# Layer-1 attention takes keys and queries ahead of values in the round that brings new weights, and layer-2 experts take VectorE's opening norms ahead of low parts

## The chip, the cores and the metric

The kernel runs on 1 core of one Trainium2 chip. The metric is the device time of one execution in microseconds. Five engines work side by side, each through its own queue in the order of the program: PE (TensorE: matmuls and transposes), DVE (VectorE), ACT (ScalarE), POOL (GpSimd) and SP, which here only issues DMAs. They wait for each other through semaphores.

## The reference, cut to what matters

Four layers, each attention and then a feed-forward part, on `x` of 8 batches x 256 tokens x 256 features in float32. Two of the eight parts are touched. The attention of layer 1 (16 heads of 64, so two halves of 8 heads):

```python
q = _split_heads(xn @ Wq)
kv = xn @ Wkv
k = _split_heads(kv[..., :INNER])
v = _split_heads(kv[..., INNER:])
mem = _split_heads(memories @ Wm)          # memories: the context, 256 tokens
k = jnp.concatenate([k, mem], axis=2)
v = jnp.concatenate([v, mem], axis=2)
attn = jax.nn.softmax(jnp.einsum('bhid,bhjd->bhij', q, k) * scale, axis=-1)
out = jnp.einsum('bhij,bhjd->bhid', attn, v)      # then out @ Wo + bo
```

and the feed-forward part of layer 2, a shared expert and seven routed ones, of which each token takes two:

```python
shared_out = _expert(x, sg, su, sd)       # silu(x @ g.T) * (x @ u.T), then @ d
logits = x @ wr.T + rb
scores, idx = jax.lax.top_k(jax.nn.softmax(logits, axis=-1), TOP_K)
```

## The kernel before, in words

Matrix products keep float32 accuracy by splitting each factor into a high part, which ACT rounds off on its way out of PSUM, and a low part, the rest, which DVE (or POOL, where the source lies in SBUF) subtracts. A product is then three matmuls (L142, L143, L144), high by high, high by low and low by high.

**Layer-1 attention** (`stage_l1_attention`) runs 16 rounds: 8 batches with the first half of the heads, then the same 8 batches with the second half. A round has 8 units `U` (4 pairs of heads x 2 tiles of 128 tokens). PE's queue is one loop over `U`: at an even `U` the values product of the last two units (`values`, L1356), then `turn(U)` (transposes of the probabilities, L1341), `scores(U + 3)` (L1332) and one or two *jobs*. A job makes something for the next round: `("kx", m)` keys and `("q", m)` queries of two pairs of heads from the tokens, `("v", 0)` and `("v", 1)` values from the tokens, `("v", 2)` and `("v", 3)` values from the context, `("km", m)` the context's keys (transposes of `mem`, L1299, where `mem` is POOL's copy of the two context value jobs, `keep_mem`, L996), and `("out", t)` the output product of the round before (L133). The table `SLOTS` says which job stands at which unit: key `(u, 0)` or `(u, 1)`, the second in PSUM bank 7 and the first in bank 6, which `values` uses too. ACT and DVE take each job out of its bank in the places that the same table gives them (`high_job`, `low_job`), so a later `values` or job in that bank waits for DVE's low part (`wait_kept`). An output job is read by DVE alone, in two operations (L1066, L1068).

A job waits for its inputs:

```python
pe.wait_ge(w_ready, half * MR + (MR if kind == "v" else 2 * m + 2))
...
    pe.wait_ge(ctx_ready if m // TPB else x_ready, r + 1)
```

`w_ready` counts slices of weights (MR = 4 of them for a half), each loaded by SP, rounded by ACT (L1182) and subtracted by DVE (L1076). Values need all four slices of the half, kx 0 and q 0 the first two. The slices of the second half come in round 7, the one that works on batch 7 and prepares round 8: two at unit 55 and two at unit 56, the latter only loaded once the former have left the two stage buffers. `x_ready` counts the split tokens of a round: ACT's high part (L1195) and POOL's low part (L989, `low_tokens`), in the first unit of the round. POOL's queue in a round is one softmax scaling per unit (`normalize`, L1001), with `low_tokens` in the first unit, `keep_mem` in the third and `low_context` in the sixth.

**Layer-2 experts** (tiles named `f_`) open with a layer norm of 16 token tiles in four groups `g` of four. For each group DVE takes statistics (L2045, L2049, L2052), POOL the power (L1990), DVE applies it (`normalize`, L2058), PE transposes (`turn_tokens`, L2279), ACT keeps the high part (L2224) and DVE the low one (`low_xnT`, L2066). PE then makes the router's logits from 64 matmuls of 16 columns, 16 to a group (`router`, printed as L133), and between these steps the first products of the shared expert for tiles 0 and 1 (`project_in`, 18 matmuls each). When all logits are there DVE chooses experts (`choose`), PE ranks them (`ranks`, queued behind `project_in(1)` and `turn_h(0)`), DVE computes where each token goes (`route`, which ends in `f_dest`, L2129), and POOL scatters the tokens to HBM with 32 indirect DMAs (L2019). The routed experts' first tile is read back from there (L1978). Meanwhile PE works on the shared expert's tiles.

Every engine's order is written out by hand in both parts.

Of the kernel before, what the change touches and what calls it, by code (L numbers as in the profile page):

```python
# [15 lines left out]
B, S, D = 8, 256, 256  # L16
# [838 lines left out]
def stage_l1_attention(nc, sh, d):  # L855

    with ExitStack() as ctx:
        def sb(name, shape, dt=F32):
# [18 lines left out]
        q, k = sb("q", [P, 2, MR, S], F32R), sb("k", [P, 2, MR, SK], F32R)  # L877
        v, mem = sb("v", [P, 2, KC, HR, P], F32R), sb("mem", [P, TPB, HR * DH1])
# [16 lines left out]
        SCORES_AFTER = {5: 0, 6: 1, 8: 2}  # L895
        SLOTS = {(0, 1): ("v", 2), (1, 0): ("v", 3), (1, 1): ("kx", 0), (2, 1): ("q", 0), (3, 0): ("km", 0), (3, 1): ("out", 0),
                 (4, 1): ("v", 0), (5, 0): ("v", 1), (5, 1): ("q", 1), (6, 1): ("kx", 1), (7, 0): ("km", 1), (7, 1): ("out", 1)}
        NORM_AT, MEM_AT, CONTEXT_AT, TOKENS_AT = 0, 2, 5, 0
        NEW_WEIGHTS = (B - 1) * NU

# [9 lines left out]
            plan(kind, n, 0, 6 + i % 2)  # L910
        for U in range(UNITS):
            i, u = divmod(U, NU)
            for late in range(2):
                if (u, late) in SLOTS:
                    kind, n = SLOTS[u, late]
                    r = i - 1 if kind == "out" else i + 1
                    if r < ROUNDS and (r >= 0 or i + 2 < B):
                        plan(kind, n, r, 6 + late, (U, late))
# [982 lines left out]
def l2_experts(nc, sh, d, ex):  # L1901

    with ExitStack() as ctx:
# [130 lines left out]
        def _(dve):  # L2034
# [7 lines left out]
            def statistics(g):  # L2042
                at = g % 2 * LN
                for t in range(LN):
                    ins = dve.bn_stats(sh.bn6[:, at + t, :], x_tile(sh, g * LN + t))  # L2045
                ins.then_inc(stats, 1)
                dve.wait_ge(stats, 2 * g + 1)
                for t in range(LN):
                    ins = dve.bn_aggr(sh.mv[:, at + t, :], sh.bn6[:, at + t, :])  # L2049
                ins.then_inc(stats, 1)  # L2050
                dve.wait_ge(stats, 2 * g + 2)
                dve.tensor_scalar(sh.var[:, at:at + LN], sh.mv[:, at:at + LN, 1], LN_EPS, None, ALU.add).then_inc(stats_ready, 1)  # L2052

            def normalize(g):
                at = g % 2 * LN
                dve.wait_ge(rstd_ready, g + 1)
                for t in range(LN):
                    ins = dve.tensor_scalar(xn[:, g * LN + t], x_tile(sh, g * LN + t), sh.mv[:, at + t, 0:1], sh.rstd[:, at + t:at + t + 1],  # L2058
                                            ALU.subtract, ALU.mult)
                ins.then_inc(xn_ready, 1)  # L2060

            def low_xnT(g):
                for c in range(KD):
                    cols = slice(g * LN * P, (g + 1) * LN * P)
                    dve.wait_ge(xnT_high, g * KD + c + 1)
                    dve.tensor_tensor(xnT[:, 1, c, cols], xnT_p[g % 2][c], xnT[:, 0, c, cols].bitcast(F32), ALU.subtract).then_inc(xnT_kept, 1)  # L2066
# [118 lines left out]
            statistics(0)  # L2185
            statistics(1)
            normalize(0)
            low_xnT(0)
            statistics(2)
            normalize(1)  # L2190
            split_router()
            low_xnT(1)
            statistics(3)
            normalize(2)
            low_xnT(2)
            normalize(3)
            masks()
            gate(0)
            low_xnT(3)
            choose()  # L2200
            gate(1)
            route()
# [69 lines left out]
        def _(pe):  # L2272
# [103 lines left out]
            turn_tokens(1)  # L2376
            project_in(0)
            turn_tokens(2)
            router(0)
            router(1)  # L2380
            turn_tokens(3)
            router(2)
            router(3)
            project_in(1)
# [871 lines left out]
```

## Time and profile before

| | us |
|---|---|
| runs before (3) | 2351.98 median, 2351.94 to 2353.64 |
| profiled execution, its own time | 2354.38 |
| its span | 2352.7 |
| PE busy | 2034.8 (86%) |
| DVE busy | 1495.6 (64%) |
| ACT busy | 1127.8 (48%) |
| POOL busy | 885.0 (38%) |
| TensorE clock granted, mean | 0.934 |

Times within the trace are counted from the start of the span. The table's shares are means over eight parts that have different limits, so they say little on any one place. The granted clock is the share of full speed at which TensorE was allowed to run: 1.00 is 2.4 GHz and 0.50 is 1.2 GHz. In the timeline a matmul's end is modelled and overlaps the next, so the distance between starts is what PE takes for it.

### The profile page before, as it was taken

The numbers are of one execution on the slowest core, as the hardware profiler recorded it, in microseconds if no ns is written. First come the engines' busy times: TensorE is split into PE (matmuls) and PEld (weight loads), VectorE is DVE, ScalarE is ACT, GpSimd is POOL, SyncE is SP. The second block draws the span as 40 slices with busy tenths as digits, with TensorE's granted clock in tenths as the row PEclk, the third lists the DMA queues.
The fourth block names the chain that finished last, engine by engine and source line by source line (L and its number), as shares of the span: only waits on it lengthen the run. The fifth ranks groups of instructions, "written<-read, shape, count | busy, mean of one in ns | idle before, by whom it ended". The sixth has DMA issues, their size and how long they took to land. (4 is left out here: it accounts for less than half of the span.)

```text
span 2352.7 us, 37315 instructions
## 1 busy us (share of the span) xinstructions
PE 2034.8 (86%) x12733; PEld 1713.4 (73%) x12740; DVE 1495.6 (64%) x3461; ACT 1127.8 (48%) x2473; POOL 885.0 (38%) x709
## 2 busy tenths in 40 slices
PE   5889967569999899999879998968999995995995
PEld 5788854357777677777659787767999994874784
DVE  6988877557888877777637114754444445564565
ACT  4777746446767667777620553322333331121442
POOL 5666534344454444544400000005224524220762
PEclk9999989889999999999979999979999997887998
DMA  5010000110000000000027001112122314311324
GB/s 191 15 62 15 6 1 1 53 35 9 6 6 10 23 5 10 6 6 5 1 80 249 22 0 64 53 39 82 67 79 95 135 34 112 133 45 38 104 86 146
DMA packets 52572, 125.28 MB, mean 53 GB/s; under 512 B 13028, under 2 KB 28525, under 8 KB 49078
## 3 DMA queue, kind: packets, MB, share of 16 engines
q1 hardware_dynamic: 35222, 95.02, 11.8%
q0 software_dynamic: 6816, 18.62, 2.5%
q10 hardware_dynamic: 10368, 9.44, 1.3%
q8 instruction: 102, 1.67, 0.3%
q14 instruction: 64, 0.52, 0.1%
HBM read 99.59 MB, written 23.48 MB: 52 GB/s over the span
## 5 line engine op out<-in xcount | busy, mean ns | idle before, releaser
L1001 POOL TENSOR_TENSOR c_probs<-c_probs,c_rsums 128x1024 f32<-128x1024 f32 x128 | 242.3, 1894 | 260.6 <-DVE c_rsums L1087 260.6
L1091 DVE TENSOR_TENSOR c_probsT<-bank,c_probsT 128x1024 fp32r<-128x1024 f32 x128 | 156.2, 1220 | 138.7 <-ACT c_probsT L1207 138.5
L1202 ACT ACTIVATE c_probs<-bank,c_negmax 128x512 f32<-128x512 f32 x256 | 174.4, 684 | 45.0 <-DVE c_negmax L1083 44.3
L118 POOL TENSOR_TENSOR rstd<-var,minus_half 128x2 f32<-128x2 f32 (+1 forms) x40 | 32.4, 810 | 424.7 <-DVE var L106 424.1
L1207 ACT ACTIVATE c_probsT<-bank 128x1024 fp32r<-128x1024 f32 x128 | 131.3, 1026 | 84.1 <-PE bank L1341 84.1
L408 POOL TENSOR_TENSOR a_probs<-a_probs,a_rsums 128x1024 f32<-128x1024 f32 x64 | 121.7, 1902 | 119.7 <-DVE a_rsums L479 119.7
L1083 DVE TENSOR_REDUCE c_negmax<-bank 128x2 f32<-128x1024 f32 x128 | 156.1, 1220 | 3.0 <-PE bank L1332 1.1
L1356 PE MATMUL bank<-c_probsT,c_v 128*128 128x256 f32 x1024 | 142.3, 293 | 9.7 <-DVE c_probsT L1091 3.8
L1341 PE MATMUL bank<-ident,c_probs 128*128 128x128 f32 x1024 | 137.2, 278 | 15.2 <-POOL c_probs L1001 8.0
L1356 PEld LDWEIGHTS bank<-c_probsT,c_v 128*128 128x128 f32 x1024 | 130.4, 195 | 20.4 <-issue 11.9
L1341 PEld LDWEIGHTS bank<-ident,c_probs 128*128 128x128 f32 x1024 | 114.6, 142 | 32.7 <-issue 20.2
L577 ACT ACTIVATE a_probs<-a_sm,a_negmax 128x256 f32<-128x256 f32 x256 | 126.4, 497 | 0.0
L1332 PE MATMUL bank<-c_k,c_q 64*128 64x512 f32 x768 | 124.8, 430 | 1.5 <-DVE c_k L1050 1.5
L2146 DVE TENSOR_TENSOR f_h<-bank,f_act_out 128x512 f32<-128x512 f32 x54 | 37.3, 691 | 102.4 <-PE bank L144 102.4
L2357 PE MATMUL bank<-f_w_split,f_hT 128*128 (+1 forms) x324 | 95.4, 294 | 2.3 <-DVE f_hT L2159 2.3
L671 PE MATMUL bank<-ident,a_probs 128*128 128x128 f32 x512 | 71.0, 284 | 29.9 <-POOL a_probs L408 21.4
L471 DVE CUSTOM_DVE_ANT_0 a_sm<-bank,a_lowered 128x256 f32<-128x256 f32 x256 | 92.7, 419 | 3.3 <-PE bank L657 3.3
L584 ACT ACTIVATE a_probsT<-bank 128x1024 fp32r<-128x1024 f32 x64 | 65.7, 1026 | 60.1 <-PE bank L671 59.0
L483 DVE TENSOR_TENSOR a_probsT<-bank,a_probsT 128x1024 fp32r<-128x1024 f32 x64 | 78.0, 1219 | 24.8 <-ACT a_probsT L584 24.5
L142 PE MATMUL bank<-f_w_split,f_xT 128*128 x228 | 88.5, 388 | 0.0
L671 PEld LDWEIGHTS bank<-ident,a_probs 128*128 128x128 f32 x512 | 59.4, 145 | 36.5 <-POOL a_probs L408 31.6
L143 PE MATMUL bank<-f_w_split,f_xT 128*128 x228 | 85.4, 375 | 0.0
(507 smaller groups left out, 6045.2 us busy)
## 6 DMA issues: line engine op xcount, KB each, us to landing
f_w_stage<-in_L_w SPq DMA_DIRECT2D x9, 2176.0 KB, 8.2
d_pieces<-in_L_tw SPq DMA_DIRECT2D x32, 512.0 KB, 4.8
h_w_stage<-in_L_w SPq DMA_DIRECT2D x8, 1024.0 KB, 6.3
x_sorted<-zero SPq DMA_DIRECT2D x1, 4864.0 KB, 21.1
y_sorted<-f_y ACTq DMA_DIRECT2D x38, 128.0 KB, 1.7
f_xs<-x_sorted ACTq DMA_DIRECT2D x34, 128.0 KB, 2.0
c_w_stage<-in_L_w SPq DMA_DIRECT2D x8, 512.0 KB, 4.2
c_ctxT<-in_ctxT SPq DMA_DIRECT2D x16, 256.0 KB, 2.8
```

Of the source, the lines that this page charges most:

```text
L408: pool.tensor_tensor(both, both, rsums[:, U % 4].rearrange("p a t -> p (a t)").unsqueeze(2).to_broadcast([P, 2 * TPB, S]), ALU.mult).then_ ...
L577: act.activation(probs[:, U % NB, a, t], sm[:, U % 3, a, t], ACT.Exp, bias=negmax[:, U % 4, a, t:t + 1], accum_out=sums[:, U % 4, a, t:t + ...
L671: ins = pe.transpose(turned_p[:, a, at:at + P], probs[:, U % NB, a, t, c * P:(c + 1) * P], sh.ident[:])
L1001: pool.tensor_tensor(probs[:, U % NB], probs[:, U % NB], rsums[:, U % 4].unsqueeze(2).to_broadcast([P, 2, SK]), ALU.mult)\
L1083: dve.tensor_reduce(negmax[:, U % 4], s_p[U % 2], AX.X, ALU.max, negate=True).then_inc(max_ready, 1)
L1091: dve.tensor_tensor(probsT[:, :, 1, U % TPB], turned_p, probsT[:, :, 0, U % TPB].bitcast(F32), ALU.subtract)\
L1202: act.activation(probs[:, U % NB, par], s_p[U % 2][:, par], ACT.Exp, bias=negmax[:, U % 4, par:par + 1], accum_out=sums[:, U % 4, par:par ...
L1207: act.activation(probsT[:, :, 0, U % TPB], turned_p, ACT.Copy).then_inc(probsT_high, 1)
L1332: ins = pe.matmul(s_p[U % 2][:, par], q[rows, a, m, t * P:(t + 1) * P], k[rows, b, m], start=(n == 0), stop=(n == 2))
L1341: ins = pe.transpose(turned_p[:, par, c * P:(c + 1) * P], probs[:, U % NB, par, c * P:(c + 1) * P], sh.ident[:])
L1356: ins = pe.matmul(values_p[:, par * S:(par + 1) * S], v[:, i % 2, kt, 2 * m + par], probsT[:, par, hl, :, kt * P:(kt + 1) * P], start=(kt ...
L2357: pe.matmul(out, high, w_out(n, c, 0), start=(c == 0), stop=False)
```

## The change

Two independent edits. In attention a second table, `TURN_SLOTS`, is used for the jobs of round 7 alone (`i == B - 1`). It puts kx 0 and q 0 where the two context value jobs stood and those where kx 0 and q 0 stood, and lets the output job and km 0 change places within unit 3. In the experts, DVE's list and PE's list are re-ordered; no operation is added or removed in either.

```diff
+        TURN_SLOTS = {(0, 1): ("kx", 0), (1, 0): ("q", 0), (1, 1): ("v", 2), (2, 1): ("v", 3), (3, 0): ("out", 0), (3, 1): ("km", 0),
+                      (4, 1): ("v", 0), (5, 0): ("v", 1), (5, 1): ("q", 1), (6, 1): ("kx", 1), (7, 0): ("km", 1), (7, 1): ("out", 1)}
...
+            slots = TURN_SLOTS if i == B - 1 else SLOTS
...
@@ VectorE, layer-2 experts
             normalize(0)
+            normalize(1)
+            statistics(2)
             low_xnT(0)
-            statistics(2)
-            normalize(1)
+            normalize(2)
+            statistics(3)
+            low_xnT(1)
+            normalize(3)
             split_router()
-            low_xnT(1)
-            statistics(3)
-            normalize(2)
             low_xnT(2)
-            normalize(3)
-            masks()
             gate(0)
             low_xnT(3)
+            masks()
             choose()
@@ TensorE, layer-2 experts
             turn_tokens(2)
+            turn_tokens(3)
             router(0)
             router(1)
-            turn_tokens(3)
             router(2)
             router(3)
             project_in(1)
```

DVE's queue in round 7 of attention, from the second pair of new weight slices on. `c_v`, `c_k` and `c_q` are the low parts of jobs, `c_probsT` that of the turned probabilities, `c_negmax` the row maxima, `c_rsums` the inverse sums and `c_attT` the sum of two halves of an output. Before:

```order
L1076 TENSOR_TENSOR c_w_split<-c_w_stage,c_w_split 128x8x128 x2
L1087 RECIPROCAL c_rsums<-c_sums 128x2
L1048 TENSOR_TENSOR c_v<-bank,c_v 128x4x128
L1091 TENSOR_TENSOR c_probsT<-bank,c_probsT 128x2x512
L1048 TENSOR_TENSOR c_v<-bank,c_v 128x4x128
L1083 TENSOR_REDUCE c_negmax<-bank 128x2
L1087 RECIPROCAL c_rsums<-c_sums 128x2
L1050 TENSOR_TENSOR c_k<-bank,c_k 128x2x256
L1091 TENSOR_TENSOR c_probsT<-bank,c_probsT 128x2x512
```

With the change, at the same place (line numbers are 3 higher):

```order
L1079 TENSOR_TENSOR c_w_split<-c_w_stage,c_w_split 128x8x128 x2
L1090 RECIPROCAL c_rsums<-c_sums 128x2
L1053 TENSOR_TENSOR c_k<-bank,c_k 128x2x256
L1094 TENSOR_TENSOR c_probsT<-bank,c_probsT 128x2x512
L1046 SCALAR_TENSOR_TENSOR c_q<-bank,c_q 128x512
L1086 TENSOR_REDUCE c_negmax<-bank 128x2
L1090 RECIPROCAL c_rsums<-c_sums 128x2
L1051 TENSOR_TENSOR c_v<-bank,c_v 128x4x128
L1094 TENSOR_TENSOR c_probsT<-bank,c_probsT 128x2x512
L1101 TENSOR_TENSOR c_attT<-bank,c_other 64x256 x2
L1086 TENSOR_REDUCE c_negmax<-bank 128x2
L1090 RECIPROCAL c_rsums<-c_sums 128x2
```

The first value job's low part has moved behind a key and a query job's; the second stands a further unit later. ACT's high parts move in the same way. POOL's queue and SP's are the same in both kernels.

PE's queue in the opening of the layer-2 experts, behind `project_in(0)`. Before:

```order
L144 MATMUL bank<-f_w_split,f_xnT 128x384
L2279 MATMUL bank<-ident,f_xn 128x128 x8
L133 MATMUL bank<-f_wr_split,f_xnT 128x16 x32
L2279 MATMUL bank<-ident,f_xn 128x128 x8
L133 MATMUL bank<-f_wr_split,f_xnT 128x16 x32
L142 MATMUL bank<-f_w_split,f_xnT 128x512
```

With the change:

```order
L143 MATMUL bank<-f_w_split,f_xnT 128x384
L144 MATMUL bank<-f_w_split,f_xnT 128x384
L2282 MATMUL bank<-ident,f_xn 128x128 x16
L133 MATMUL bank<-f_wr_split,f_xnT 128x16 x64
L142 MATMUL bank<-f_w_split,f_xnT 128x512
```

The fourth group's transposes now stand ahead of all router matmuls, which follow each other without a break.

DVE's queue in the same opening, from the second group's statistics on (`f_xn` is a group's norm applied, `f_xnT` two low parts of a group). Before:

```order
L2052 TENSOR_SCALAR var<-mv 128x4
L2058 TENSOR_SCALAR f_xn<-X,mv,rstd 128x256 x4
L2066 TENSOR_TENSOR f_xnT<-bank,f_xnT 128x512 x2
L2045 BN_STATS bn<-X 128x6 x4
L2049 BN_AGGR mv<-bn 128x2 x4
L2052 TENSOR_SCALAR var<-mv 128x4
L2058 TENSOR_SCALAR f_xn<-X,mv,rstd 128x256 x4
L2070 CAST f_wr_split<-f_wr 128x2x8
L2072 TENSOR_TENSOR f_wr_split<-f_wr,f_wr_split 128x2x8
L2066 TENSOR_TENSOR f_xnT<-bank,f_xnT 128x512 x2
```

With the change:

```order
L2055 TENSOR_SCALAR var<-mv 128x4
L2061 TENSOR_SCALAR f_xn<-X,mv,rstd 128x256 x8
L2048 BN_STATS bn<-X 128x6 x4
L2052 BN_AGGR mv<-bn 128x2 x4
L2055 TENSOR_SCALAR var<-mv 128x4
L2069 TENSOR_TENSOR f_xnT<-bank,f_xnT 128x512 x2
L2061 TENSOR_SCALAR f_xn<-X,mv,rstd 128x256 x4
L2048 BN_STATS bn<-X 128x6 x4
L2052 BN_AGGR mv<-bn 128x2 x4
L2055 TENSOR_SCALAR var<-mv 128x4
L2069 TENSOR_TENSOR f_xnT<-bank,f_xnT 128x512 x2
```

Groups 0 and 1 are normed back to back, and each group's statistics and norm now stand ahead of the low part of a group two before it.

## Rows read from the trace of the kernel before

**Rows 1.** Who waited for whom, TensorE, 790 to 850 us: total, times, longest.

```profile
PE bank L142 <- issue: 7.3, 1, 7.3
```

**Rows 2.** Timeline, turn into round 7: start, duration, operation, idle before and releaser.

```profile
808.90 2.15 PE L1356 MATMUL bank<-c_probsT,c_v 128*128 128x256 f32 x16
...
814.52 1.28 POOL L989 TENSOR_TENSOR c_x_split<-c_xnT,c_x_split 128x512 fp32r<-128x512 f32 x1 [0.32 <-ACT c_x_split L1195]
...
817.69 2.36 DVE L1076 TENSOR_TENSOR c_w_split<-c_w_stage,c_w_split 128x1024 fp32r<-128x1024 f32 x2
819.97 0.16 DVE L1087 RECIPROCAL c_rsums<-c_sums 128x2 f32<-128x2 f32 x1
...
820.15 0.77 PE L142 MATMUL bank<-c_w_split,c_ctx_split 128*128 128x512 f32 x1 [7.33 <-issue]
...
829.33 2.14 PE L1356 MATMUL bank<-c_probsT,c_v 128*128 128x256 f32 x16
```

**Rows 3.** Timeline, TensorE, an undisturbed round: first job, second job, values.

```profile
904.97 0.50 PE L142 MATMUL bank<-c_w_split,c_ctx_split 128*128 128x512 f32 x1
...
908.50 0.50 PE L142 MATMUL bank<-c_w_split,c_ctx_split 128*128 128x512 f32 x1
...
911.67 2.14 PE L1356 MATMUL bank<-c_probsT,c_v 128*128 128x256 f32 x16
```

**Rows 4.** Windows: length, busy PE, PEld, DVE, ACT, POOL, granted clock, DMA.

```profile
814.00:816.00 2.00, 0.00 (x0) 0.00 (x0) 1.97 (x4) 1.50 (x2) 1.48 (x2) 0.93 0.90 314
...
824.00:826.00 2.00, 2.00 (x10) 1.18 (x8) 0.56 (x2) 1.21 (x2) 0.00 (x0) 0.51 0.00 0
```

**Rows 5.** Timeline, VectorE and GpSimd in the middle of round 7.

```profile
830.30 0.67 DVE L1050 TENSOR_TENSOR c_k<-bank,c_k 128x512 fp32r<-128x512 f32 x1
...
832.32 2.54 POOL L996 TENSOR_TENSOR c_mem<-c_v 128x512 f32<-128x512 f32 x2
...
833.45 1.23 DVE L1091 TENSOR_TENSOR c_probsT<-bank,c_probsT 128x1024 fp32r<-128x1024 f32 x1 [2.47 <-ACT c_probsT L1207]
...
840.77 1.90 DVE L1068 TENSOR_TENSOR X<-X,c_bo 128x256 f32<-128x256 f32 x1
```

**Rows 6.** Timeline, opening of the layer-2 experts, VectorE and GpSimd.

```profile
1560.72 1.38 DVE L2058 TENSOR_SCALAR f_xn<-X,mv,rstd 128x256 f32<-128x256 f32 x4
...
1560.89 1.24 POOL L1990 TENSOR_TENSOR rstd<-var,minus_half 128x4 f32<-128x4 f32 x1 [0.91 <-DVE var L2052]
...
1565.39 1.40 DVE L2045 BATCH_NORM_STATS2 bn<-X 128x6 f32<-128x256 f32 x4
...
1567.32 1.38 DVE L2058 TENSOR_SCALAR f_xn<-X,mv,rstd 128x256 f32<-128x256 f32 x4
...
1576.96 1.29 DVE L2066 TENSOR_TENSOR f_xnT<-bank,f_xnT 128x512 fp32r<-128x512 f32 x2 [1.68 <-ACT f_xnT L2224]
```

**Rows 7.** Timeline, opening of the layer-2 experts, TensorE.

```profile
1562.15 1.97 PE L2279 MATMUL bank<-ident,f_xn 128*128 128x128 f32 x8 [8.54 <-DVE f_xn L2058]
1568.74 1.97 PE L2279 MATMUL bank<-ident,f_xn 128*128 128x128 f32 x8 [4.63 <-DVE f_xn L2058]
1570.37 0.78 PE L142 MATMUL bank<-f_w_split,f_xnT 128*128 128x512 f32 x1
...
1576.49 3.72 PE L133 MATMUL bank<-f_wr_split,f_xnT 128*128 128x16 f32 x32
1580.06 1.77 PE L2279 MATMUL bank<-ident,f_xn 128*128 128x128 f32 x8
1581.48 6.98 PE L133 MATMUL bank<-f_wr_split,f_xnT 128*128 128x16 f32 x32
1588.31 0.77 PE L142 MATMUL bank<-f_w_split,f_xnT 128*128 128x512 f32 x1
```

**Rows 8.** Timeline, where the routing ends: GpSimd, TensorE.

```profile
1600.86 1.21 POOL L2019 DMA_INDIRECT x_sorted<-f_xn,f_dest  x1 [25.53 <-DVE f_dest L2129]
...
1644.84 0.69 PE L2301 MATMUL bank<-ident,f_xs 128*128 128x128 f32 x2 [7.13 <-DMA f_xs<-x_sorted]
```

More of the change, by code:

```diff
@@ L912, in stage_l1_attention @@
             i, u = divmod(U, NU)
+            slots = TURN_SLOTS if i == B - 1 else SLOTS
             for late in range(2):
-                if (u, late) in SLOTS:
-                    kind, n = SLOTS[u, late]
+                if (u, late) in slots:
+                    kind, n = slots[u, late]
                     r = i - 1 if kind == "out" else i + 1
```

## The prediction

> **What bounds the kernel now.** I read the page first: TensorE is busy for 86% of the span, VectorE for 64%. That is a mean over eight parts, so for each edit I went to the stretch that it touches: first who waited for whom, then the timeline of every engine around the longest wait, then short windows for the granted clock. The middle of layer-1 attention is TensorE's: in an undisturbed round two jobs with the turn and the scores between them, up to the next values product, take 911.67 - 904.97 = 6.70 us with no gap [rows 3]. Only the turn into round 7 is not so. TensorE stands still for 7.33 us there, the one long wait of that stretch [rows 1], and starts the first context value job at 820.15, just after VectorE has subtracted the last two weight slices (817.69 + 2.36 = 820.05) [rows 2]. The reader should see that the releaser named "issue" is no cause: the end of the slices is. From there to the next values product TensorE needs 829.33 - 820.15 = 9.18 us [rows 2] instead of 6.70, because the clock went from 1.00 to 0.50 at about 815.7, after some 2.9 us of standing still, and came back only at about 826 [rows 4]. So round 7 loses 7.33 + 2.48 = 9.8 us.
>
> The layer-2 experts open with a chain, not with a full engine. TensorE waits 4.63 us for the second group's norm [rows 7], which VectorE puts behind the first group's low part and the third group's statistics (1565.39 to 1567.3) [rows 6]. The 64 router matmuls end at 1588.31 [rows 7]; 32 of them take 3.57 us (1576.49 to 1580.06) at full clock and the other 32 take 6.83 us (1581.48 to 1588.31), at half. From them hangs the choice, the ranks, `f_dest`, and the 32 scatters: GpSimd was idle for 25.53 us until `f_dest` came, and TensorE later waits 7.13 us for the first scattered tile [rows 8]. So the end of the logits sets this stretch, and TensorE's own tiles have 7 us to spare.
>
> **Attention, step by step.** All engines do the same until 812.8. Then TensorE meets kx 0, which needs two slices of the new half, there since about 812, and the split tokens of round 8. These are ready at 814.52 + 1.28 = 815.80 [rows 2]; no step ahead of them is moved. The wait began at 820.15 - 7.33 = 812.82 and becomes 815.85 - 812.82 = 3.0 us.
>
> At full clock kx 0, turn, scores, q 0, and v 2 end 6.70 us later, at 822.55 [rows 3]. v 2 needs all slices, 820.05, and stands at about 820.8, so it waits for nothing: what covers the late slices is kx 0 to q 0. VectorE is the other limit. Its queue is unchanged up to the inverse at 819.97 [rows 2]; behind that stand kx 0's low part (0.67, started at 820.1), the turned probabilities (1.22) and q 0's low part, which I take as kx 0's (0.67) [rows 5]: with overlaps of 0.1 each 822.5, and the values product needs bank 6 free of q 0. I take 822.65. Against 829.33 that is **6.7 us** earlier.
>
> Off this goes the clock. It had fallen at 815.7 [rows 4], before 815.85, so I expect TensorE to start kx 0 at half speed. Bounds: nothing if it stays at full, 2.48 if it stays low as long as before. Since TensorE now works without a break from 815.85, where before it stood idle for a further 4.3, I take 1.5. Left: 5.2.
>
> Off goes also what the new order does behind it. The context's second value job moves from unit 57 to unit 58 and GpSimd copies both (2.54 for the two [rows 5]) ahead of unit 60's scaling; km 0 now follows the output job instead of going before it. VectorE's low part of v 3 lands near 7.5 to 8.2 us behind the start of the values product, GpSimd's last copy (half of 2.54) 1.3 later, at 9.5, and TensorE asks for it at 9.2: 0.3 us. The output job's two additions come a unit earlier, ahead of the row maxima of unit 62, with L1068's 1.90 [rows 5] in a place where VectorE had room for less; I work that through to 0.7 us of wait at unit 61's turn. Together **1.0 us**, bounds 0 and 2 (each twice as long). By a row of this trace L1068 is 1.90 for 256 columns [rows 5], far above what a 512-column low part takes from PSUM (0.67), and the 0.7 rests on its staying so. The Trainium skill, page "SBUF — State Buffer", section "Who interferes with whom", has a reason: a VectorE instruction with two SBUF inputs and a GpSimd one that reads SBUF exclude each other, and the second to issue waits. By that rule the addition would be short if it came first, with GpSimd's scaling held up instead; the sum would be 0.7 better or the same. I go by the row.
>
> Attention: 5.2 - 1.0 = **4.2 us** gained, bounds 6.7 - 0 - 0 = 6.7 and 6.7 - 2.5 - 2.0 = 2.2. It passes to the end in full, as the rounds behind are TensorE's and alike.
>
> **Experts, step by step.** The first group's norm ends at 1560.72 + 1.38 = 1562.1; the second's power is ready at 1560.89 + 1.24 = 1562.13 [rows 6], so the second norm ends at 1563.6 instead of 1568.7. TensorE turns group 0 from 1562.15 and group 1 right behind (1.63 to 1.77 each at half clock [rows 7]), to 1565.6. Meanwhile VectorE does the third statistics (1565.39 to 1567.3 before: 2.0 with its last step [rows 6]), 1563.6 to 1565.6, and group 0's low part (1.29), to 1566.9. `project_in(0)` starts at 1566.95, not 1570.37. With the turn behind it it took 1576.49 - 1570.37 = 6.12 us [rows 7]; so 1573.1. The fourth norm: third 1566.95 to 1568.3, fourth statistics to 1570.3, low part to 1571.6, fourth norm to 1573.0, each by the durations of [rows 6], just in time. The fourth turn takes 0.8 at full clock, so the routers start at **1573.9**, and cost 3.57 + 6.83 = 10.4 as before if the clock falls after the same length of narrow matmuls: 1584.3 against 1588.31, **4.0 us** gained. The parts: 2.6 from the earlier start (1576.49 to 1573.9) and 1.4 because the fourth turn (1580.06 to 1581.48 [rows 7]) has left the chain's slow half. `masks` costs nothing: it lies on VectorE while the routers run.
>
> Bounds. Should `project_in(0)` run wholly at half clock, it takes some 1.7 more (12 matmuls at 0.43 and 6 at 0.32 by starts in the trace, 7.0 against 5.3): 2.3 gained. Should the clock stay up through the routers, 32 x (0.213 - 0.112) = 3.3 more: 7.3 gained. Behind the logits all is as before, GpSimd's chain moves as a whole, and TensorE's spare 7.1 us covers its own tiles.
>
> **Sum.** 4.2 + 4.0 = 8.2 us. The profiled execution took 2354.38 with a span of 2352.7, so it would be 2346.2; the median of the runs shown lies 2.4 lower, at 2351.98, which gives **2343.8**. Bounds: 2351.98 - 6.7 - 7.3 = 2338.0 and 2351.98 - 2.2 - 2.3 = 2347.5.
>
> **Rivals.** *The clock is kind in both places*: kx 0 starts at full speed or soon gets it, and the narrow routers keep it longer. For it: the fall before came at the very end of a 2.9 us pause, and the runs of narrow matmuls fell only after 3.6 us. Against: at the same pause it did fall. Time 2351.98 - 6 - 6.5 = 2339.5.
>
> *Half of it is eaten*: either GpSimd's copies and VectorE's earlier output additions cost what attention wins, so that only 4.0 stays (2348.0), or the scatters are not bound by `f_dest`, so that only 4.2 stays (2347.8). Against the second: the 25.53 us of idle that `f_dest` ended, and 7.13 us of wait on the scattered tile [rows 8]. For the first: that chain is my longest.
>
> *The change does nothing that is seen*: it would need both of these; 2352.
>
> *Slower*: in attention GpSimd's copy of the context values stands ahead of unit 60's scaling, and v 3's low part now reaches it a unit later. By my times GpSimd ends that scaling 11.35 us behind the start of the values product and TensorE asks for it at 12.3. From 1.0 us of further lateness on TensorE waits one for one, and because the maxima of later units hang on VectorE behind it, up to three units (some 5 us each) could be paid. It decides at 1.0 + 8.2 + 4.7 = 14 us late; paid in full: 2351.98 - 8.2 + 15 = 2358.8. Against: nothing in the rows makes v 3 later than a unit.
>
> **How the numbers follow.** A measurement of this kernel can tell about 0.2%, 4.7 us, from no change, so "faster" ends at 2347.3. Forecast 0.58, kind clock 0.15, half eaten 0.18, nothing 0.05, slower 0.04. Faster: the first two and a third of the half eaten, 0.79; the same 0.17; slower 0.04. The range goes from 2339.0 to 2349.0: it leaves out part of the kind clock and the last two cases.
>
> **What would show it.** In the trace of the changed kernel: TensorE's wait at the turn into round 7 is near 3.0 us and ends with GpSimd's L992 (L989 now); the values product that stood at 829.33 stands near 824; a short wait at km 0 and at the turn of unit 61; no wait at v 2. In the experts the second group's turn starts at about 1.8 us behind the first instead of 6.6, `project_in(0)` waits for the first group's low part, the routers form one block of about 10.4 us with a fall of the clock inside, and the first scatter comes 4 us sooner relative to the first turn. I am wrong if TensorE's first wait is much over 3 us, if v 2 or the values product waits for VectorE by more than a microsecond, if the clock falls sooner in the routers' block, or if a wait of several microseconds shows up at unit 60 or 61.

## The result, and the profile after

The changed kernel takes 2335.61 us, the median of 7 runs (2331.57 to 2338.27); the kernel before, timed beside it, 2351.94 (7 runs, 2340.35 to 2356.78). The ratio is 0.9942 with a 95% interval of 0.9926 to 0.9958: 13.6 us faster, between 9.9 and 17.4. The forecast was a gain of 8.2 us, to 2343.8; that gain lies below the interval, so the real one is larger than worked out.

The profiled execution took 2338.27 us with a span of 2336.6. The first part of its page, busy time, share and instructions of each engine:

```profile
PE 2030.9 (87%) x12740; PEld 1709.7 (73%) x12740; DVE 1497.2 (64%) x3461; ACT 1128.5 (48%) x2473; POOL 885.1 (38%) x709
```

The busy share says no more than before: the kernel changed at two turns, and these have to be read.

**The turn into round 7.** The timeline of the kernel after, TensorE first, then the GpSimd and VectorE rows that it depends on; it answers to [rows 2].

```profile
810.27 2.15 PE L1359 MATMUL bank<-c_probsT,c_v 128*128 128x256 f32 x16
...
817.31 0.55 PE L142 MATMUL bank<-c_x_split,c_w_split 128*128 128x256 f32 x1 [3.12 <-POOL c_x_split L992]
...
825.26 2.14 PE L1359 MATMUL bank<-c_probsT,c_v 128*128 128x256 f32 x16
...
834.92 0.63 PE L1302 MATMUL bank<-ident,c_mem 128*128 128x128 f32 x4 [0.29 <-POOL c_mem L999]
...
841.84 1.06 PE L1344 MATMUL bank<-ident,c_probs 128*128 128x128 f32 x8 [1.01 <-DVE c_probsT L1094]
...
815.89 1.27 POOL L992 TENSOR_TENSOR c_x_split<-c_xnT,c_x_split 128x512 fp32r<-128x512 f32 x1 [0.32 <-ACT c_x_split L1198]
...
819.06 2.36 DVE L1079 TENSOR_TENSOR c_w_split<-c_w_stage,c_w_split 128x1024 fp32r<-128x1024 f32 x2
```

All times of this execution stand 1.37 us later than in the one before (810.27 against 808.90 for the same values product), so rows are compared from that row on. The 7.33 us of waiting has become 3.12, ended by GpSimd's low part of the tokens (815.89 + 1.27 = 817.16). The last slices still end at 821.42, but nobody waits for them. The next values product comes 14.99 us behind the first; before it was 829.33 - 808.90 = 20.43 [rows 2]. That is 5.44 earlier. Windows over the same place (length, busy time of PE, PEld, DVE, ACT, POOL, granted clock, DMA share, GB/s), to set beside [rows 4]:

```profile
814.00:816.00 2.00, 0.19 (x2) 0.00 (x0) 2.00 (x2) 1.74 (x4) 1.68 (x2) 1.00 0.84 320
816.00:818.00 2.00, 0.69 (x3) 0.72 (x4) 1.94 (x4) 1.06 (x1) 1.17 (x1) 0.75 0.76 261
818.00:820.00 2.00, 2.00 (x11) 2.00 (x10) 1.97 (x2) 1.06 (x1) 0.00 (x0) 0.50 0.06 24
820.00:822.00 2.00, 2.00 (x15) 1.50 (x14) 2.00 (x4) 1.32 (x2) 0.43 (x1) 0.90 0.00 0
```

The clock falls after 2.8 us of standing still (2.9 before), but TensorE starts at once, and by about 820.4 the clock is back (0.90 over the last window). Before, it was low from 815.7 to 826.

**The opening of the layer-2 experts**, timeline of TensorE and GpSimd after, for [rows 7] and [rows 8]:

```profile
1552.74 3.67 PE L2282 MATMUL bank<-ident,f_xn 128*128 128x128 f32 x16 [8.57 <-DVE f_xn L2061]
1557.32 0.79 PE L142 MATMUL bank<-f_w_split,f_xnT 128*128 128x512 f32 x1 [0.91 <-DVE f_xnT L2069]
...
1562.99 1.91 PE L2282 MATMUL bank<-ident,f_xn 128*128 128x128 f32 x16
1564.65 10.83 PE L133 MATMUL bank<-f_wr_split,f_xnT 128*128 128x16 f32 x64
1575.34 0.77 PE L142 MATMUL bank<-f_w_split,f_xnT 128*128 128x512 f32 x1
...
1586.59 1.21 POOL L2022 DMA_INDIRECT x_sorted<-f_xn,f_dest  x1 [24.98 <-DVE f_dest L2132]
...
1630.41 0.69 PE L2304 MATMUL bank<-ident,f_xs 128*128 128x128 f32 x2 [6.98 <-DMA f_xs<-x_sorted]
```

The 4.63 us of waiting for the second norm is gone. From the first turn to the end of the routers it is 22.60 us (1552.74 to 1575.34) against 26.16 (1562.15 to 1588.31 [rows 7]). The wait for the first scattered tile, 6.98 against 7.13, has moved along whole.

**Where the time went.** I cut each profiled execution at the same five rows of its timeline and took differences of starts. "Turn": from VectorE's first low part of new weight slices (`c_w_split`) to its last row maxima of layer 1 (`c_negmax`). "Ffn": on to its copy `d_mb`. "Middle": on to the first norm of the layer-2 experts. "Route": on to `f_dest`. "Tiles": on to layer 3's first norm. "Rest": to the end of the span.

```
             start   turn    ffn   middle  route   tiles   rest    span
before      809.80  362.58  56.92  331.42  39.03  380.76  372.19  2352.7
after       811.17  358.15  53.61  328.38  34.17  381.55  369.57  2336.6
```

The turn gives 4.4 us (forecast 4.2) and the route 4.9 (forecast 4.0). But the ffn, in which no instruction was moved, gives 3.3, the middle 3.0 and the rest 2.6. These three are what the sum did not have. Each row is one execution, so the experiments have to say which of these differences return.

### The profile page after: what moved, and what is told of

It reads as the page before. It is cut to its first block and busy times, and to the rows that moved or that the text cites. A ratio compares the mean times of both kernels' runs of the same rounds, so it can differ in the third digit from the quotient of the medians.

```text
span 2336.6 us, 37323 instructions
## 1 busy us (share of the span) xinstructions
PE 2030.9 (87%) x12740; PEld 1709.7 (73%) x12740; DVE 1497.2 (64%) x3461; ACT 1128.5 (48%) x2473; POOL 885.1 (38%) x709
## 5 line engine op out<-in xcount | busy, mean ns | idle before, releaser
L483 DVE TENSOR_TENSOR a_probsT<-bank,a_probsT 128x1024 fp32r<-128x1024 f32 x64 | 78.0, 1219 | 26.2 <-ACT a_probsT L584 26.0
```

## The experiments

**Each edit alone, and none.** The theories are A, an edit acts only in its own place; B, it also acts on what follows, through where TensorE's clock falls; C, the experts' edit is worth more than its stretch. (For e3_null, A says that the opening of layer 1's feed-forward part moves by several us without any edit, B that it does not.)

```diff
 e1_attention (on the kernel before, with the table of the change)
+            slots = TURN_SLOTS if i == B - 1 else SLOTS
 e2_experts (on the kernel before, all of both lists)
+            normalize(1)
+            statistics(2)
             low_xnT(0)
...
+            turn_tokens(3)
             router(0)
 e3_null: the kernel before, unchanged
```

> Only the attention edit. Theory A (the edit acts only where it stands; the rest of the 13.6 us is the TensorE clock falling otherwise in stretches that neither edit touches): from the values product at the turn into round 7 to that of unit 60 it is 4.4 us shorter than before, as with both edits, and the time is 4 to 5 us below before, ratio 0.998. Theory B (the earlier end of round 7 moves the parts behind it into a kinder position to the clock every time, the first part of layer 1's feed-forward above all): the stretch is the same 4.4 us shorter, and the time is 9 to 11 us lower, ratio 0.9955.

> Only the experts' edit. Both theories: from the first turn of the opening to the first scatter 33.9 us (38.7 before), that is 3.6 us from the shorter chain to the last router matmul and up to 1.3 from the clock in the product behind it; time 4 to 5 us below before, ratio 0.998. Theory C (the experts' edit brings more than its own stretch, since the scatter then falls otherwise on the weights' transfers): 8 us or more, with the difference behind the first scatter.

> The kernel before, unchanged, as a measure of what a repeated run moves without any edit. Theory A: its times spread over some 10 us, its ratio lies within 0.998 to 1.002, and its profile is offset against that of before by several us in both directions in stretches such as the first attention part and the opening of layer 1's feed-forward part. Theory B: the offsets stay under 2 us in those stretches, since there the clock falls the same way each time.

Measured: e1_attention 0.996 (0.9947 to 0.9973), 9.4 us (6.3 to 12.4); e2_experts 0.9986 (0.9974 to 0.9999), 3.3 us (0.2 to 6.1); e3_null 1.0004 (0.9989 to 1.0019). So e1 falls where theory B had it and above what the 4.4 us of the turn alone would give, and e2 is far from the 8 us or more of theory C. The same cuts:

```
             start   turn    ffn   middle  route   tiles   rest    span
e3_null     805.88  362.50  56.95  328.16  38.96  380.30  372.35  2345.1
e1_attent.  802.17  358.15  53.65  328.37  39.26  380.54  372.46  2334.6
e2_experts  806.09  362.48  56.97  330.96  34.21  381.30  369.79  2341.8
```

The surplus is not one thing. The ffn's 3.3 us belong to the attention edit (53.65 with it alone, 56.97 without), and the opening is the same in both executions of the unchanged kernel (56.92 and 56.95), as B said. The middle is 328 or 331 for reasons that no edit explains: the unchanged kernel has 331.42 in one execution and 328.16 in the other. In these five executions 2.6 in the rest go with the experts' edit, with 0.8 to 1.0 lost in the tiles; further kernels, below, take that back. The start, where nothing is changed, runs from 802 to 811, so a span alone, or a single time, tells nothing below 10 us here; stretches and medians do.

**Why an untouched stretch is shorter.** Timeline of TensorE and windows (columns as above) at the feed-forward opening of layer 1, before:

```profile
1225.68 3.58 PE L1614 MATMUL bank<-d_gT,d_tb 9*128 9x8 f32 x16 [0.65 <-DVE d_G L1516]
```

```profile
1224.00:1228.00 4.00, 3.08 (x19) 2.99 (x20) 1.05 (x5) 0.00 (x0) 0.00 (x0) 0.67 0.00 0
1228.00:1232.00 4.00, 3.38 (x16) 3.29 (x17) 0.23 (x1) 0.00 (x0) 0.00 (x0) 0.50 0.00 0
1232.00:1236.00 4.00, 4.00 (x22) 4.00 (x22) 1.83 (x3) 0.00 (x0) 0.00 (x0) 0.55 0.25 56
```

and after, the same matmuls and the same distances from them:

```profile
1220.95 1.95 PE L1617 MATMUL bank<-d_gT,d_tb 9*128 9x8 f32 x16 [0.64 <-DVE d_G L1519]
```

```profile
1219.30:1223.30 4.00, 2.71 (x24) 2.53 (x24) 1.24 (x6) 0.00 (x0) 0.00 (x0) 0.99 0.00 0
1223.30:1227.30 4.00, 3.79 (x20) 3.79 (x21) 0.79 (x2) 0.00 (x0) 0.00 (x0) 0.59 0.00 0
1227.30:1231.30 4.00, 4.00 (x38) 4.00 (x37) 3.20 (x5) 0.00 (x0) 0.00 (x0) 1.00 0.64 163
```

Sixteen tiny matmuls take 3.58 us at half clock or 1.95 at full. Before, the clock is low for most of the twelve microseconds shown (0.67, 0.50, 0.55); after, it is low only in the middle four. The wait ahead of them is the same (0.65 and 0.64 us on VectorE's `d_G`). Windows over the whole opening, from the last row maxima to `d_mb`, before and then after:

```profile
1172.37:1229.29 56.92, 40.52 (x164) 29.35 (x162) 24.57 (x74) 16.24 (x47) 8.02 (x6) 0.79 0.22 82
1169.32:1222.93 53.61, 37.20 (x164) 26.63 (x162) 24.56 (x74) 16.26 (x47) 8.03 (x6) 0.87 0.24 87
```

The same 164 matmuls keep TensorE busy for 40.52 us before and 37.20 after, which is the 3.3; VectorE, ScalarE and GpSimd take the same time in both. With a mean clock of 0.79 and 0.87, TensorE is at half speed for some 24 of 56.9 us before and some 14 of 53.6 after. So it is where the clock falls in this work, and for how much of it. What decides the place was asked of five more kernels, which add useless transposes on TensorE (their results are written over, and none of the real work is left out), or save time in another way. The theories were A2, the shorter opening comes with the new order of jobs however long the round takes; B2, it comes with how much sooner the opening is reached.

```diff
 f1_before_fill20 (20), f3_before_fill8 (8): on before; f2_early_fill11 (11): on e5_tokens_early; f4_after_fill12 (12): on after
+                for _ in range(20 if U == 100 else 0):
+                    pe.transpose(turned_p[:, 0, 0:P], probs[:, U % NB, 0, 0:P], sh.ident[:])
 e5_tokens_early (on after), GpSimd's low parts; ScalarE's high parts alike
-                if u == TOKENS_AT and 1 <= i < ROUNDS - 1:
-                    low_tokens(i + 1)
+                if (u == TOKENS_AT and 1 <= i < ROUNDS - 1 and i != B - 1) or U == NEW_WEIGHTS - 2:
+                    low_tokens(B if U == NEW_WEIGHTS - 2 else i + 1)
```

> Both edits, and the split of round 8's tokens two units sooner (ACT and GpSimd, in unit 54), so that the wait of 3.1 us on GpSimd's low part at the turn into round 7 goes. If that wait and the half clock behind it are what the attention edit left: no wait over 0.3 us before kx 0, the clock stays full, the turn (values product to values product) takes 11.5 to 12 us instead of 15.0, bound then by VectorE's queue with the late weight slices, and the time is 2 to 3.5 us below the changed kernel, some 16 below before. Rival: VectorE's late slices and q 0's low part hold the values product where it was; 0 to 1 us.

> The kernel before, with 20 useless transposes ahead of unit 100's turn in attention (some 2.4 us of TensorE at full clock; they write what the turn then writes over). Measured so far: from attention's last row maxima to the bias sums of the next part 56.9 us in three kernels without the attention edit, 53.6 in two with it (4.4 us earlier), and 56.5 where the same place comes 5.7 us earlier. Theory B2 (the place of that stretch relative to the last rise of the clock at the turn into round 7 decides; the edit itself does not): a shift of +2.4 gives a length other than 56.9, and the time is less than 2.4 us above before, possibly below. Theory A2 (the length goes with the edit, for a reason of its own in the queues): 56.9, and the time 2.4 us above before.

> The kernel with the tokens split early, with 11 useless transposes ahead of unit 100's turn (some 1.3 us), which brings the stretch behind attention back from 5.7 to 4.4 us earlier than before. Theory B2: its length falls from 56.5 to 53.6, as in the two kernels at 4.4, so the time is 2.9 - 1.3 = 1.6 us or more below the kernel without these transposes, 2334 or less against before's 2351.9. Theory A2: 56.5, the time 1.3 us higher.

> The kernel before with 8 useless transposes there (some 1.0 us later). One look at the length of the same stretch: 56.9 by theory A2; by B2 a value that need not be 56.9. Attention around it keeps its length but for the 1.0 us under both.

> The changed kernel with 12 useless transposes there (some 1.4 us), so 3.0 us earlier than before instead of 4.4. One look: by A2 the length stays 53.6; by B2 it may leave it, towards 56.9.

Measured, sorted by how much longer or shorter than before the turn is (its stretch less 362.5), with all kernels of this study. The last column, read from short windows, says how many us behind the last row maxima the granted clock first falls:

```
                      turn against before   ffn                          first fall
before, e3, e2, g1       0.0 to 0.1         56.92, 56.95, 56.97, 56.94   1.8 to 1.9
e6_dve_only             +0.2                56.84                        1.6
f1_before_fill20        +0.8                56.75                        1.4
f3_before_fill8         +0.9                56.40                        0.9
f4_after_fill12         -3.0                56.70                        1.3
e4_km_first             -3.5                53.34                        2.3
g2_after_fill_x         -4.1                53.75                        2.9
e1_attention, after     -4.4, -4.4          53.65, 53.61                 2.7, 2.7
f2_early_fill11         -4.5                53.69                        2.8
e5_tokens_early         -5.7                56.48                        1.0
```

B2 holds for the stretch and A2 falls. Kernels with the same shift have the same opening within 0.1 us; it comes in two lengths, near 53.6 and near 56.6, with nothing between; the new order of jobs has the long opening in f4_after_fill12 (1.4 us of useless transposes added) and in e5_tokens_early (1.3 us saved), and e5 gets the short one back when f2 wastes 1.2. The last column says it more directly: in all fourteen profiles the opening is long where the first fall comes 0.9 to 1.9 us behind the row maxima, and short where it comes 2.3 to 2.9 behind. Theory B2 as recorded counted from the last rise of the clock at the turn into round 7; that can't be the reference, since e5 and f2 have no fall there. What fixes the place of the fall is left open. The timeline of TensorE in f4_after_fill12 has the slow matmuls of before:

```profile
1214.05 3.57 PE L1619 MATMUL bank<-d_gT,d_tb 9*128 9x8 f32 x16 [0.64 <-DVE d_G L1521]
```

f1_before_fill20 was meant to come 2.4 us later and came 0.8 later: in that execution the clock was back sooner at the turn into round 7, ahead of the added transposes, and the turn took 19.04 us from values product to values product in place of 20.43. So a shift of +2.4 was not tried.

In whole times this can hardly be told: f1_before_fill20 0.9993 (0.9981 to 1.0005), f2_early_fill11 0.9956 (0.9938 to 0.9973), e5_tokens_early 0.9945 (0.9926 to 0.9964), and one execution each of 2342.93 for f3_before_fill8 and 2330.18 for f4_after_fill12, the shortest profile of all, with the long opening, by its start of 801.44 and a middle of 328.27. So the mechanism is shown in the stretch. Its worth to the whole, 3.3 us, has one median behind it: e1_attention's 9.4 us (6.3 to 12.4) leaves out 4.4 and takes in 4.4 + 3.3. Of f2_early_fill11 I expected 1.6 us or more below e5_tokens_early, and their medians are alike, 2336.82 and 2336.35.

e5_tokens_early also tells what the remaining 3.12 us of wait are worth. It is gone there and the clock stays full. Timeline of TensorE, e5_tokens_early:

```profile
808.72 2.15 PE L1359 MATMUL bank<-c_probsT,c_v 128*128 128x256 f32 x16
...
815.58 1.06 PE L1344 MATMUL bank<-ident,c_probs 128*128 128x128 f32 x8 [1.38 <-DVE c_probsT L1094]
...
820.58 0.50 PE L142 MATMUL bank<-c_w_split,c_ctx_split 128*128 128x512 f32 x1 [1.42 <-DVE c_k L1053]
...
822.40 2.16 PE L1359 MATMUL bank<-c_probsT,c_v 128*128 128x256 f32 x16 [0.16 <-DVE c_q L1046]
```

From product to product it is 13.68 us, where I had expected 11.5 to 12 and the kernel after has 14.99. VectorE's queue with the slices in it (1.38 and 1.42 us of waits behind `c_probsT` and `c_k`) is late next, and of 3.1 us only 1.3 come out. The time gains nothing that can be told from the kernel after (ratio 0.9945 beside 0.9942); the opening behind is the long one again, which takes back more than the 1.3.

**km 0 ahead of the output job**, as in the order before:

```diff
-        TURN_SLOTS = {(0, 1): ("kx", 0), (1, 0): ("q", 0), (1, 1): ("v", 2), (2, 1): ("v", 3), (3, 0): ("out", 0), (3, 1): ("km", 0),
+        TURN_SLOTS = {(0, 1): ("kx", 0), (1, 0): ("q", 0), (1, 1): ("v", 2), (2, 1): ("v", 3), (3, 0): ("km", 0), (3, 1): ("out", 0),
```

> The changed kernel with the output job and km 0 of the turn in their old order in unit 3 (km 0 first). My account of the 1.3 us that the new order leaves behind the turn (0.3 for km 0 on GpSimd's copy, 1.0 for the turned probabilities behind the output's additions): km 0 waits about 1.2 us for the copy instead of 0.3, the 1.0 us goes, so attention from the first new weight slices to the last row maxima is 358.0 to 358.4 us against 358.15, no better. Rival: the additions were the whole of it, 357.0. What the next part's opening takes then follows from the shift (53.6 at -4.4, 56.5 at -5.7).

Measured: one execution, 2337.06 us beside 2343.69 of the kernel before, turn 359.03 against 358.15 after. Timeline of TensorE:

```profile
830.03 0.63 PE L1302 MATMUL bank<-ident,c_mem 128*128 128x128 f32 x4 [2.19 <-POOL c_mem L999]
```

km 0 waits 2.19 us for GpSimd's copy instead of 0.29 (I had expected 1.2), the wait of 1.0 at unit 61 is gone as expected, and the turn is 0.9 longer. g2_after_fill_x, which has the attention of the kernel after unchanged, took 358.36, so the swap inside unit 3 is worth 0.7 to 0.9 us.

**The experts' edit, engine by engine, and a shift by itself.**

```diff
 e6_dve_only: VectorE's new order alone, on before
 g1_pe_only: on before, TensorE's part alone
+            turn_tokens(3)
             router(0)
 g2_after_fill_x: on after, at routed tile 10
+                for _ in range(38 if r == 10 else 0):
+                    pe.transpose(turned_p[:, 0:P], xs[:, r % XB, 0:P], sh.ident[:])
```

> The kernel before with VectorE's new order in the experts' opening, TensorE's order as before. If the earlier norms are what brings project_in(0) forward, the routers start 2.5 us earlier and end 2.5 to 3.5 us earlier, first norm to f_dest 35.5 to 36.5 us (39.0 before, 34.2 with both). If VectorE's order alone is all of it, 34.2; if it needs TensorE's, 39.0.

> The kernel before with TensorE's new order in the experts' opening (the fourth turn ahead of the routers), VectorE's as before. The fourth norm ends at the same time as before, some 20 us into the opening, later than the routers then want it, so TensorE waits 3 us ahead of the fourth turn: first norm to f_dest 39 to 41 us, no gain or a loss. Rival: the 1.4 us by which the fourth turn is faster at full clock come out of this alone, 37.6.

> The changed kernel with 38 useless transposes ahead of routed tile 10 of the experts (some 4.6 us of TensorE at full clock), so that everything behind it comes about as late, counted from f_dest, as without the experts' edit. The last stretch, from layer 3's first norm to the end, took 369.6 and 369.8 us in the two kernels with the experts' edit and 372.2 to 372.5 in three others. If the place relative to the clock decides: 371 to 372.5. If the experts' edit makes the rest shorter by itself: 369.6.

Measured, one execution each:

```
                 route   tiles   rest    time
e6_dve_only      34.18  381.62  369.38  2340.29
g1_pe_only       44.82  380.47  371.49  2358.95
g2_after_fill_x  35.64  383.30  368.99  2336.51
```

Timeline of TensorE, e6_dve_only:

```profile
1554.85 3.67 PE L2279 MATMUL bank<-ident,f_xn 128*128 128x128 f32 x16 [8.57 <-DVE f_xn L2058]
...
1565.92 3.72 PE L133 MATMUL bank<-f_wr_split,f_xnT 128*128 128x16 f32 x32
1569.49 1.40 PE L2279 MATMUL bank<-ident,f_xn 128*128 128x128 f32 x8
1570.54 6.97 PE L133 MATMUL bank<-f_wr_split,f_xnT 128*128 128x16 f32 x32
1577.37 0.77 PE L142 MATMUL bank<-f_w_split,f_xnT 128*128 128x512 f32 x1
```

VectorE's order alone gives all of the route's gain: 34.18 against 34.17, and 22.52 us from the first turn to the routers' end against 22.60. TensorE's order gains nothing on top; the fourth turn between the routers costs about what it costs ahead of them. Alone it loses 5.8 us, where I had expected 0 to 2. Some 3.1 of these are waits: the fourth group's turn then waits 2.87 us for a norm that VectorE does late, the third 0.23 (who waited for whom, TensorE, g1_pe_only: total, times, longest; before it was two waits of 8.5 and 4.63):

```profile
PE bank L2279 <- DVE f_xn L2058: 16.3, 4, 8.5
```

The other 3.3 are the clock's. It is at half through all 64 router matmuls, which take 13.66 us of starts (1580.62 to 1594.28) in place of 3.57 + 6.83 = 10.4; timeline and windows of g1_pe_only:

```profile
1580.62 13.80 PE L133 MATMUL bank<-f_wr_split,f_xnT 128*128 128x16 f32 x64
1580.60:1594.30 13.70, 13.70 (x67) 13.70 (x65) 1.79 (x5) 0.75 (x2) 0.00 (x0) 0.50 0.01 2
```

g2_after_fill_x was to give the 4.9 us back just behind the route, so that the rest would come at the old place. The tiles grew by 1.8 us, less than meant, and the rest stayed at 368.99; the route, with nothing changed in it, came out 1.5 longer. (In the eight kernels with VectorE's new order the route was between 34.2 and 35.6 us, in the five with the old lists between 37.7 and 39.3, so a single one is good to about a microsecond and a half; why is told below.) The fill undid nothing, so whether the 2.6 in the rest also come from a fall of the clock at another place is left open.

## Why the prediction was too small

**Attention, the turn: right in mechanism and size.** "Near 3.0 us, ended by L992": 3.12. TensorE took up kx 0 at half speed, as taken, and had it for some 3.1 us (817.31 to about 820.4); from there to the values product it needed 7.95 us in place of 6.70, so the clock cost 1.25 where I took 1.5. Values product 5.2 earlier after the clock: 5.44. That v 2 and the values product wait for nothing held too. km 0's wait 0.3: 0.29, but it cost nothing, since from this values product to the next it is 10.03 us before and 10.04 after. Unit 61's turn 0.7: a wait of 1.01, and 1.06 lost from product to product. The whole term, 4.2, measured 362.6 - 358.15 = 4.4.

That wait rested on the output's second addition, which I left as long as before (1.90 [rows 5]). It took 1.78; timelines of GpSimd and VectorE after, and of a VectorE addition before that also has both inputs in SBUF, twice the columns, and nothing running on GpSimd:

```profile
834.73 1.90 POOL L1004 TENSOR_TENSOR c_probs<-c_probs,c_rsums 128x1024 f32<-128x1024 f32 x1
835.12 1.78 DVE L1071 TENSOR_TENSOR X<-X,c_bo 128x256 f32<-128x256 f32 x1
...
1466.46 0.69 DVE L1737 TENSOR_TENSOR X<-X,e_xo 128x512 f32<-128x512 f32 x1
```

The Trainium skill, "SBUF — State Buffer", "Who interferes with whom", says that such an addition and a GpSimd instruction that reads SBUF exclude each other, and that the second to issue waits. The trace agrees: in all 32 of these additions, 16 before and 16 after, GpSimd's scaling started first, by 0.27 to 0.39 us, and the addition ended 0.28 us behind it. The 0.7 or 0 that this rule could have made of the term needed the addition to come first; the edit did not bring that about, and no run tried it.

**The step that failed** is "It passes to the end in full, as the rounds behind are TensorE's and alike". The rounds behind did pass it on. The feed-forward opening behind the rounds did not: TensorE's clock falls there before and after, and 4.4 us earlier it falls at another place of the work and is low for less of it, which costs 3.3 less. The sum had no term for this. So the attention edit is worth 4.4 + 3.3 = 7.7 us by stretches (9.4 measured, 6.3 to 12.4). I had looked at the granted clock only where the edit was.

**Experts: right in the start, wrong in one part of the block.** Counted from the first turn, `project_in(0)` starts 3.64 us sooner (8.22 [rows 7], now 4.58; forecast 3.4) and waits 0.91 for the first group's low part as said. The routers start 2.4 sooner (14.34 [rows 7], now 11.91; forecast 2.6), and their block with what interrupts it has gone from 11.82 to 10.69, 1.1 us (forecast 1.4). So it is 3.6 us to the routers' end, in place of 4.0, no more than `project_in(0)` had won already. Of the two parts that I gave, "1.4 because the fourth turn has left the chain's slow half" is no gain of TensorE's order, since e6_dve_only keeps that turn between the routers and ends them as soon (22.52).

**"Behind the logits all is as before"** looks wrong in this pair of profiles and is right for the edit. From the routers' end to the first scatter it was 12.55 us [rows 7, 8] and is 11.25. The timeline of VectorE has it, before:

```profile
1593.56 0.29 DVE L2105 TENSOR_TENSOR f_chosen<-f_first,f_second 128x128 f32<-128x128 f32 x1
1595.90 0.29 DVE L2107 COPY f_totals<-bank 128x128 f32<-128x128 f32 x1 [2.06 <-PE bank L2369]
```

and after:

```profile
1580.67 0.29 DVE L2108 TENSOR_TENSOR f_chosen<-f_first,f_second 128x128 f32<-128x128 f32 x1
1581.63 0.29 DVE L2110 COPY f_totals<-bank 128x128 f32<-128x128 f32 x1 [0.67 <-PE bank L2372]
```

VectorE's count waits for TensorE, which has to finish `project_in(1)` first. Windows, columns as above, from the routers' end on, before:

```profile
1590.30:1592.30 2.00, 2.00 (x7) 1.52 (x5) 1.97 (x30) 0.60 (x1) 0.00 (x0) 0.50 0.00 0
1592.30:1594.30 2.00, 2.00 (x8) 1.71 (x7) 1.44 (x10) 0.00 (x0) 0.00 (x0) 0.58 0.00 0
```

and after:

```profile
1577.30:1579.30 2.00, 2.00 (x9) 1.59 (x8) 1.97 (x29) 0.60 (x1) 0.00 (x0) 0.78 0.00 0
1579.30:1581.30 2.00, 2.00 (x15) 1.92 (x14) 1.56 (x12) 0.55 (x2) 0.00 (x0) 1.00 0.00 0
```

The clock is back 2.8 us behind the routers' end instead of 5.7, and the wait is 1.4 shorter. But this comes with either list. f3_before_fill8, which has the old lists in the experts, shows the short wait, and f4_after_fill12, which has the new ones, the long one:

```profile
1585.94 0.29 DVE L2109 COPY f_totals<-bank 128x128 f32<-128x128 f32 x1 [0.88 <-PE bank L2371]
1577.07 0.29 DVE L2112 COPY f_totals<-bank 128x128 f32<-128x128 f32 x1 [2.05 <-PE bank L2374]
```

From the routers' end to the first scatter in us, sorted by when the clock is back to full behind the routers' end:

```
                clock back after 2.8 to 3.6 us         clock back after 5.5 to 6.1 us
old lists       f1 11.25, f3 11.37                     before 12.55, e3 12.47, e1 12.73
new lists       after 11.25, e2 11.32, e6 11.34,       f4 12.63, e4 12.64, g2 12.68
                f2 11.54, e5 11.60
```

(g1_pe_only, with TensorE's new list alone, lies between: 4.6 us and 12.07.) The routers' end, on the other hand, comes 26.1 to 26.2 us behind the first turn in all five with the old lists, and 22.5 to 22.6 in seven of the eight with VectorE's new one (22.0 in f4). So the edit is worth 3.6 us. The other 1.3 of the 4.9 from the first norm to the first scatter (40.14 [rows 6, 8], now 35.28) are where the clock stood in these two executions, and that the measured route came out above my 4.0 is luck. It is the ffn's lesson on a smaller scale.

**Not in the sum at all:** -2.6 in the rest and +0.5 to 1.0 in the tiles, which go with the experts' edit in e2_experts, e6_dve_only and the kernel after (rest 369.4 to 369.8, against 372.2 to 372.5 in before, e3_null and e1_attention). The other kernels break this up. With the edit the rest also takes 371.8 (e4_km_first), 371.0 (f2) and 370.6 (e5), without it 370.7 (f1) and 371.0 (f3). So more than the edit sets it, if the edit sets it at all, and its cause stays open.

**The sum, again:** 4.4 + 3.3 + 3.6 = 11.3 us have come back in every pair of kernels at these shifts, against 13.6 (9.9 to 17.4) measured. Without the 3.3 it is 8.0, near the forecast of 8.2 and below the interval. What is left between 11.3 and 13.6 is not explained; the 1.3 of the route and the 2.6 less 0.8 of rest and tiles are single executions.

**The rivals.** "The clock is kind in both places" had the right actor and the wrong places: at kx 0 and in the routers, where I looked, it fell as forecast, and it was kinder in the feed-forward opening. "Half of it is eaten": the output additions ate 1.06 us and not the half, and the scatters did hang on `f_dest` (24.98 us of GpSimd's idle time ended by it, and 6.98 of wait left on the first scattered tile). "Nothing" and "slower" had nothing to them: no wait of several microseconds came at units 60 or 61.

## What to carry to other kernels

A gain of a few microseconds can change on its way to the end of the kernel wherever TensorE's clock falls behind it: list the low windows of the whole trace, not those at the edit, and widen the range by what their work costs at half clock (here 3.3 us in one place and 1.3 in another, either way). Judge small edits by stretches between the same rows and with an unchanged kernel beside them; here the untouched start alone ran from 801 to 811 us. Before a difference in a stretch is put down to an edit, look for it in kernels without the edit: the 1.3 us behind the routers stood in two of them. And when an edit has a part on two engines, run each alone: here one engine's new order had all of the gain, and the other's alone lost 5.8.

## What was unexpected of the hardware

The place at which the granted clock falls repeats. Some 360 us behind the turn, the feed-forward opening was the same within 0.1 us in kernels with the same shift (56.92, 56.95, 56.97; 53.61, 53.65, 53.69), and from the shift of the kernel after, 1.2 to 1.4 us in either direction moved it by 3. So useless work at the right distance can win time in a stretch: f2_early_fill11's turn was 1.2 us longer and its opening 2.8 shorter than e5_tokens_early's. As whole times they are alike (0.9956 and 0.9945), so this is nothing to tune by. What sets the place of the fall no run here shows.
